# Leaky-score attention: 64 low-part subtractions move to GpSimd, the small shift-column operations to VectorE

### Which function is being tuned?

```python
def _L2_gnn_ref(adjacency, features, W, attn):
    h = features @ W
    s1, s2 = h @ attn[:256, 0], h @ attn[256:, 0]
    e = jax.nn.leaky_relu(s1[:, None] + s2[None, :], negative_slope=0.2)
    e = jnp.where(adjacency > 0, e, NEG_BIG)
    attention = jax.nn.softmax(e, axis=1)
    h_prime = attention @ h
    return jax.nn.elu(h_prime)

x = x + _L0_gnn_ref(h, adj, L0_gnn_W)
...
x = x + _L2_gnn_ref(adj, h, L2_gnn_W, L2_gnn_attn)
...
x = x + _L3_gnn_ref(h, adj, L3_gnn_WQ, L3_gnn_WK, L3_gnn_WV, L3_gnn_we, L3_gnn_be)
```

### Which lines change?

The 64 subtractions of `low` leave VectorE and are the whole of GpSimd's program in this stage. The 45 shift-column operations of chunks 1 to 3 leave GpSimd; VectorE does them in four portions for each chunk, in steps 8 to 11, 23 to 26 and 39 to 42. The order of everything else stays.

```diff
+        COLUMNS_AT = {1: 8, 2: 23, 3: 39}
...
-        def shift_columns(eng, vec, done, base, c):
+        def shift_columns(dve, done, base, c):
...
-            step(vec.tensor_scalar(none, nearest[:, r, 1], -0.25, -0.75, ALU.min, ALU.max))
...
+            step(dve.tensor_tensor(up, up, s12[:, r, 0], ALU.add))
+            yield
...
         def l2_pool(pool):
-            for c in range(1, C):
-                pool.wait_ge(nearest_ok, 2 * TC * (c + 1))
-                shift_columns(pool, nc.gpsimd, pool_step, STEPS * (c - 1), c)
+            A = A2
+            for n in range(NT):
+                pool.wait_ge(A.hi, n + 1)
+                nc.gpsimd.tensor_tensor(probs_hl[n % 4][:, 1], probs[n % 3], probs_hl[n % 4][:, 0], ALU.subtract
+                                        ).then_inc(A.lo, 1)
...
-            def low(n):
-                dve.wait_ge(A.hi, n + 1)
-                dve.tensor_tensor(probs_hl[n % 4][:, 1], probs[n % 3], probs_hl[n % 4][:, 0], ALU.subtract
-                                  ).then_inc(A.lo, 1)
...
                 joined(n)
-                if n:
-                    low(n - 1)
                 if n in MAX_AT:
                     nearest_half(2 * TC + MAX_AT[n])
+                for chunk in range(1, C):
+                    if n == COLUMNS_AT[chunk]:
+                        dve.wait_ge(nearest_ok, 2 * TC * (chunk + 1))
+                        columns = shift_columns(dve, l2p, count[0] + STEPS * chunk, chunk)
+                    if 0 <= n - COLUMNS_AT[chunk] < 4:
+                        next(columns)
...
-            low(NT - 1)
```

More of the change, by code:

```diff
@@ L977, in adjacency_net @@
         s2_out, span_ok, near_ok = sem("l2_s2_spread"), sem("l2_span"), sem("l2_near")
-        nearest_ok, pool_step, shift_ok = sem("l2_nearest"), sem("l2_pool_step"), sem("l2_shift_cols")
+        nearest_ok, shift_ok = sem("l2_nearest"), sem("l2_shift_cols")
         rows_ok, shifts_kept = sem("l2_rows_turned"), sem("l2_shifts_kept")
@@ L1000, in step @@
                 ins.then_inc(done, 1)
-                eng.wait_ge(done, count[0])
-            step(vec.tensor_scalar(none, nearest[:, r, 1], -0.25, -0.75, ALU.min, ALU.max))
[L1003 to L1012, removed]
-            hi, mid, lo = (shift_cols[:, r, 3 + i::6] for i in range(3))
@@ L1014, in shift_columns @@
[L1014 to L1018, removed]
+                dve.wait_ge(done, count[0])
+            step(dve.tensor_scalar(none, nearest[:, r, 1], -0.25, -0.75, ALU.min, ALU.max))
+            step(dve.tensor_scalar(none, none, 0.25, 2 * NEG, ALU.add, ALU.mult))
+            step(dve.tensor_scalar(up, nearest[:, r, 1], span[:, 3:4], None, ALU.mult))
@@ new lines, in shift_columns @@
+            step(dve.tensor_tensor(up, up, s12[:, r, 0], ALU.add))
+            yield
+            step(dve.tensor_scalar(above, up, 2.0 ** 126, 0.0, ALU.min, ALU.max))
+            step(dve.tensor_scalar(above, above, 0.8, 0.0, ALU.mult, ALU.add))
+            step(dve.tensor_scalar(lk, up, 0.2, 0.0, ALU.mult, ALU.add))
+            step(dve.tensor_tensor(lk, lk, above, ALU.add))
+            yield
+            step(dve.tensor_tensor(ab_cols[:, :, 0], s1_over[:, r], none, ALU.subtract))
+            step(dve.tensor_tensor(ab_cols[:, :, 1], s1_fifth[:, r], lk, ALU.subtract))
@@ L1020, in adjacency_net @@
+            step(dve.tensor_tensor(ab_cols[:, :, 1], ab_cols[:, :, 1], none, ALU.add))
+            yield
+            hi, mid, lo = (shift_cols[:, r, 3 + i::6] for i in range(3))
+            step(dve.tensor_copy(hi, ab_cols))
+            step(dve.tensor_tensor(ab_rest, ab_cols, hi, ALU.subtract))
+            step(dve.tensor_copy(mid, ab_rest))
+            step(dve.tensor_tensor(lo, ab_rest, mid, ALU.subtract))
+            dve.sem_inc(shift_ok, 1)
+            yield
         STEPS = 15
@@ L1189, in l2_vector @@
             dve.wait_ge(nearest_ok, 2 * TC)
-            shift_columns(dve, dve, l2p, count[0], 0)
+            for _ in shift_columns(dve, l2p, count[0], 0):
+                pass
             def joined(n):
```

### What does the profiler show before the change?

One profiled execution on the slowest core, in us unless ns is written; L12 is line 12 of the kernel. 1 busy time (PEld: TensorE's weight loads), 2 busy tenths in 40 slices (PEclk: granted clock), 3 DMA queues, 4 the chain that ended last, 5 costly groups with the idle time before them and its releaser, 6 DMA issues.

```text
span 1144.4 us, 22860 instructions
## 1 busy us (share of the span) xinstructions
PE 882.4 (77%) x8512; PEld 596.8 (52%) x8512; DVE 868.7 (76%) x1617; ACT 731.7 (64%) x834; POOL 123.8 (11%) x202
## 2 busy tenths in 40 slices
PE   2545699999578985529899875737889889889986
PEld 1535466666345664414555453404666666656665
DVE  3978578888644577578797576649999999999993
ACT  3973666666460101616677676439889889898883
POOL 1000000000006882001111000000001000000101
PEclk9568799999888998857999897958999999999999
DMA  9900000000000000000000001980000000000000
GB/s 346 387 1 1 1 1 2 1 0 1 10 1 1 1 1 1 1 0 1 1 1 1 1 2 55 279 190 1 11 11 18 9 9 9 18 9 9 10 20 11
DMA packets 25762, 40.98 MB, mean 36 GB/s; under 512 B 2401, under 2 KB 23137, under 8 KB 23649
## 3 DMA queue, kind: packets, MB, share of 16 engines
q1 hardware_dynamic: 21104, 35.92, 9.6%
q10 hardware_dynamic: 4592, 4.20, 1.1%
HBM read 31.72 MB, written 8.39 MB: 35 GB/s over the span
## 4 chain that ended last, share of the span: by engine, by line
issue 34%; PE 20%; DVE 7%; ACT 4%; POOL 2%; DMA 1%; SPq 1%; POOLq 0%; ACTq 0%; DVEq 0%
PE psum L424 3%; PE psum L815 2%; PE psum L813 2%; PE psum L1068 2%; PE psum L1069 2%; PE psum L1070 2%; PE psum L1054 1%; PE psum L1058 1%; DVE arena L1182 1%; PE psum L794 1%; PE psum L801 1%; POOL arena L1538 1%; PE psum L1056 1%; DVE arena L1195 1%; DMA qk_rows<-arena 1%
## 5 line engine op out<-in xcount | busy, mean ns | idle before, releaser
L1499 ACT ACTIVATE arena<-arena,row_min 128x2048 fp8e4<-128x2048 f32 x128 | 253.4, 1995 | 42.4 <-DVE row_min L1464 41.2
L1402 PE MATMUL psum<-arena 128*128 128x512 f16 x512 | 153.3, 407 | 65.4 <-DVE row_min L1464 42.5
L1464 DVE CUSTOM_DVE_ANT_0 arena<-psum,arena 128x1024 f32<-128x1024 f32 x128 | 155.9, 1219 | 15.3 <-PE psum L1402 13.5
L1464 DVE CUSTOM_DVE_ANT_0 arena<-psum,arena,row_min 128x1024 f32<-128x1024 f32 x128 | 163.6, 1279 | 2.0 <-PE psum L1402 1.1
L1415 PE MATMUL psum<-head_bit,arena 128*128 128x128 bf16 x2048 | 126.1, 220 | 3.1 <-issue 3.0
L1415 PEld LDWEIGHTS psum<-head_bit,arena 128*128 128x128 fp8e4 x2048 | 117.7, 98 | 19.5 <-issue 15.9
L1425 PEld LDWEIGHTS psum<-arena 128*128 128x128 fp8e4 x2048 | 80.2, 101 | 42.6 <-issue 34.8
L598 PE MATMUL psum<-arena 128*128 128x512 f16 (+1 forms) x384 | 95.8, 388 | 4.2 <-POOLq L140 4.2
L1402 PEld LDWEIGHTS psum<-arena 128*128 (+1 forms) x512 | 39.1, 100 | 106.7 <-issue 55.3
L1425 PE MATMUL psum<-arena 128*128 128x64 f16 x2048 | 86.5, 198 | 5.5 <-DVE arena L1473 4.5
L424 PE MATMUL psum<-arena 128*128 128x256 f16 (+2 forms) x480 | 78.5, 322 | 12.6 <-ACT arena L724 4.8
(11 more groups left out here) (227 smaller groups left out, 1743.3 us busy)
## 6 DMA issues: line engine op xcount, KB each, us to landing
arena<-adj SPq DMA_DIRECT2D x16, 1024.0 KB, 8.1
arena<-qk_rows SPq DMA_DIRECT2D x48, 128.0 KB, 3.3
qk_rows<-arena SPq DMA_DIRECT2D x16, 256.0 KB, 4.0
arena<-x ACTq DMA_DIRECT2D x1, 2048.0 KB, 27.2
x_save<-arena SPq DMA_DIRECT2D x1, 2048.0 KB, 8.6
arena<-qk_rows SPq DMA_DIRECT2D x4, 512.0 KB, 9.6
arena<-x_save SPq DMA_DIRECT2D x16, 128.0 KB, 2.0
out<-arena SPq DMA_DIRECT2D x16, 128.0 KB, 1.7
```

The costliest lines, as they stand in the source:

```text
L1402: last = pe.matmul(psum[:, 2 * buf + c, :], q4[:, h, bass.ds(n * P, P)], k4[:, h, HB * q + CH * c:HB * q + CH * c + CH], start=True, stop= ...
L1464: dve.tensor_tensor_reduce(ms[h % 4][:, q], psum[:, 2 * buf:2 * buf + 2, :].rearrange("p a b -> p (a b)"), m3[par][:, HB * q:HB * q + HB], ...
L1499: act.activation(picks[par][:, h].rearrange("p (a b) -> p a b", a=2), ms[h % 4], ACT.Sign, bias=row_min[:, 1, h:h + 1], scale=-1.0, satura ...
```

### How fast was the old version?

| what | value |
|---|---|
| time, median of 3 | 1145.48 us |
| the profiled execution: its own time, its span | 1146.21 us, 1144.4 us |
| PE, DVE, ACT, POOL busy in the span | 882.4, 868.7, 731.7, 123.8 us |
| L1199 (`low`) on DVE | 64 of 128x512, 44.0 us, mean 687 ns |
| L1195 (`joined`) on DVE | 64 of 128x512, 43.9 us, mean 685 ns |
| L1182 (`nearest_half`) on DVE | 32 of 128x1024, 40.0 us, mean 1249 ns |
| L1215 and L1220 (the finish of a row tile) on DVE | 16 of each, 6.7 us each |
| PE waiting at L1068 for DVE L1199, and for ACT L1102 | 1.2 us, 6.6 us |

### Faster or slower?

New time over old: 1.0126, so slower.

The changed kernel takes 1161.18 us (median of 4 runs, 1152.58 to 1166.42) against 1145.38 us before (4 runs, 1144.25 to 1146.86): a ratio of 1.0126, 95% interval 1.0082 to 1.0170, so slower by some 15 us. The profiled execution took 1166.42 us, with a span of 1164.7 us; it is the longest of the four, so its parts overstate the median by 5 us.

What follows compares the result with a forecast made beforehand. TensorE was taken to set the pace at 2.18 us a step, except VectorE in the first 12 steps. Terms of 3 + 2 + 1.4 - 1.5, some 5 us more, gave 1150 us, range 1140 to 1164.

Steps and rivals of the forecast that it cites:

- GpSimd's subtraction is off the path in an undisturbed step: Undisturbed loop steps: the 128x512 subtraction on GpSimd, estimated at 1.4 us, alone fits in TensorE's 2.18 us.
- a scan and a subtraction exclude each other and make chunk 0's steps 2.6 us: Chunk 0's 12 scan steps: scan and subtraction cannot overlap, so 1.22 + 1.4 = 2.6 us a step instead of 2.35.
- this term of +3 us: Chunk 0: 12 scan steps, each 0.27 us longer, add 3 us to the kernel.
- The 1 or 2 us that the prediction gives to collisions in chunk 1: Chunk 1: scans, subtractions, row tiles and columns sum to 39 us, about the chunk's present time, so 1 or 2 us lost.
- The shift columns: Chunk 1: counted as 3 us within the 39 us sum of scans, subtractions, row tiles and columns.
- The counter-case: Whole loop: GpSimd works between the scan's accesses, collisions vanish, TensorE sets the pace, 1141 us; chance of faster 0.25.

### Why the prediction got the direction and not the cause

The prediction said 1150 us, 1140 to 1164, slower with a chance of 0.60. The kernel took 1161.18 us, slower by 1.26% (0.82 to 1.70%): inside the range, but the loss was some 15 us and not 5, and its cause was not among the terms of the sum.

**The main cause.** VectorE got small operations between its joins that its full steps had no room for; TensorE's steps stretched; and TensorE's clock, whose falls come in or just behind its waits, was at 1.2 GHz for longer. With the shift columns alone moved to VectorE and the low parts left there, the kernel already took 1161.15 us (ratio 1.0132); with the low parts alone on GpSimd and the columns left out it took 1150.81 us (1.0029). With the changed kernel's waits filled by 57 extra matmuls, it took 1147.07 us, and its profile showed no low clock in the loop behind the first eight steps. So its distance from the kernel before, taken beside it in each case, went from 15.8 us to 2.9 (1147.07 against 1144.20) by medians: some 13 us went with the fill, and 3 stayed. The same fill of the three turns between chunks left the kernel before where it was (0.9992).

**How the loss divides.** Of the 41 us of low clock that the fill took away, the kernel before has 10 too. By that share about 10 of the 13 us are the low clock that the change added, and about 6 of the 15.8 us are the longer steps, less what the move of the low part gives back; both are estimates. That the longer steps cost time by themselves is measured: with the columns alone moved, the second eight steps took 20.6 us against 17.5 at the same clock of 1.00, and chunk 1 took 45.0 against 41.6 at the same 0.96.

**That GpSimd's subtraction is off the path in an undisturbed step.** Right, and better than forecast: it takes 1.15 us alone, not the 1.4 estimated by doubling the 128x256 addition.

**That a scan and a subtraction exclude each other and make chunk 0's steps 2.6 us.** Half right. They do exclude each other: a subtraction that started 0.8 us before the end of a scan took 1.83 us instead of 1.15. The Trainium skill, page "SBUF — State Buffer", section "Who interferes with whom", says that VectorE and GpSimd hold a shared pair of ports as an exclusive lock for a whole instruction, and that a VectorE instruction with two SBUF inputs meets a GpSimd instruction that reads SBUF there; the trace agrees for operations with two inputs, with 1.83 us for the subtraction under the scan, with 2.11 us instead of 1.25 for a scan that started 0.13 us after a subtraction, and with 1.00 us instead of 0.17 for a VectorE addition on four columns while a subtraction ran. A VectorE operation with one input tensor, on four columns, was held in the same way (1.13 us instead of 0.17). But the steps with a scan and no columns took 2.18 us, not 2.6: 1.15 + 1.22 is 2.4 us in sum, and the two overlap a little at their ends, while the join goes beside GpSimd. The first eight steps got 2.2 us shorter, up to 1.5 of them by 3 us less of low clock there. So this term of +3 us had the wrong sign. The 1 or 2 us that the prediction gives to collisions in chunk 1 are neither shown nor refuted: with the low parts alone on GpSimd, that chunk took 46.2 us instead of 41.6, and 10 us more at the lower clock account for up to 4.8 of it.

**The shift columns.** This is the step that failed. The prediction has them as 3 us in its sum of the work of VectorE and GpSimd in chunk 1, where it expects 1 or 2 us of loss, and nowhere in chunk 0. In chunk 0 they come in steps 8 to 11, each with a scan. With the low part on VectorE, a portion of four took 0.87 us and the step 3.22 us, against the 2.35 us that VectorE's step took before. In the changed kernel the low part is gone from VectorE, but up to two operations of a portion take 1.0 to 1.1 us instead of 0.17, as they wait for GpSimd, and TensorE's steps there are 2.4 to 3.8 us. With the scans moved out of these steps, the eight steps took 18.5 us instead of 26.2. The columns had been free on GpSimd, where the same operations took 0.2 to 1.7 us and nobody waited for them.

**The clock.** It is absent from the prediction, and by the estimate above it is the larger part. Time at the lower level behind the first eight steps of the loop went from 10 to 41 us in the two profiles; there a step takes 4.08 us, not 2.18, so the 31 us are worth up to 14. The Trainium skill, page "TensorE: Matmul & The Clock Gate", section "HAM oscillation — how this bites in real kernels", describes a kernel that waits 3 to 5 us for a DMA between bursts of matmuls, whose clock drops in these waits, so that the next burst runs cold. The trace agrees that falls go with waits, with 0.83 and 0.74 of the full clock in the second eight steps and in chunk 1, and 1.00 once the waits were filled; it differs in their length, as here the waits are shorter: falls came in or up to 1.4 us behind waits of 1.55, 1.78 and 2.21 us. Nor are they the change's alone: the kernel before has the waits of 2.21 us at the turns, and two falls there, of 3.4 and 6.8 us. What the change brought is a fall in the stretched steps that lasted 34.1 us, and one more in chunk 1.

**The counter-case**, that the collisions vanish in the three steps of lead and the kernel takes 1141 us, holds for TensorE's pace in the steps with a scan and no columns, 2.18 us, though the collisions themselves stay. Its time was not reached even without the columns: with the low parts alone moved the kernel took 1150.81 us, with 20 us of low clock behind the first eight steps where the kernel before has 10.

**What stays open.** The time differs between executions: the changed kernel ran from 1152.58 to 1166.42 us, and one of eight runs with the fills took 1161.37. Whether the length of the low stretches makes this difference is not shown, as the mean clock of the changed kernel's four runs (0.893 for the longest, 0.897 for the shortest, 0.891 and 0.900 between) does not follow the time. Why it stays at the lower level for 34 us, in which TensorE is busy for 31.1 of 34.0 us, no run here tells. Nor is it shown that the stretched steps bring the low clock: with the low parts alone moved and no step of chunk 0 longer than before, the clock fell behind the first turn and stayed low for 13.7 us. Removing the stretched steps of chunk 0 gave little: the changed kernel with scans and columns in different steps took 1158.08 us, with low clock in chunks 1 and 2. In chunk 1 GpSimd also holds larger operations of VectorE, a scan for 2.11 us and a row tile's operation for 1.37 us where they take 1.25 and 0.42 alone; what that costs was not measured apart. Which of the remaining waits brings a fall was not separated, since the fill was put in all of them at once.

### What carries over to other kernels?

A small operation was free on an engine with nothing to do and was not on one whose steps were full: compare the sum of each kind of step with the pace of the limiting engine, not the engine's busy share of the loop. Where TensorE sets the pace, price a new wait twice: its length, and what the steps behind it cost if the clock falls, here 1.90 us a step. Look at the granted clock stretch by stretch in both kernels: stretches at the same clock show the cost of the waits alone. To tell the two apart, fill the waits with matmuls whose result is overwritten, and do the same to the kernel before as a control, with the clock of its profile looked at too.

### What was not expected of the hardware?

- A subtraction of 128x512 on GpSimd, f32 and f16 to f16, takes 1.15 us alone, less than twice the 0.73 us of an addition of 128x256.
- A VectorE operation on four columns takes 1.00 to 1.13 us instead of 0.17 where it starts under GpSimd's subtraction: the waiting goes both ways, and the small one pays what is left of the large one.
- 57 more matmuls in TensorE's waits made the loop shorter by 15.8 us in the profiles, and the kernel by 14.1 us by the medians.
- TensorE's granted clock stayed at half for 34 us while the engine was busy for 31.1 us of them. A wait of 2.21 us at a turn was followed by a fall at two of the three turns before, and not at the other.
- A fill of matmuls with 12 rows held the clock at 1.00 through chunk 0's stretched steps but moved the time by nothing that can be measured (1159.87 us); the clock fell later, in chunk 1, and stayed low for as long in all.
